# Loading U as packets of four consecutive nodes, and 21 instead of 26 opening turns of the identity

**Profiler page.** One profiled execution on the slowest core, in us unless ns is written; L12 is line 12 of the kernel. 1 busy time (PEld: TensorE's weight loads), 2 busy tenths in 40 slices (PEclk: granted clock), 3 DMA queues, 4 the chain that ended last, 5 costly groups with the idle time before them and its releaser, 6 DMA issues.

```text
span 508.6 us, 11488 instructions
## 1 busy us (share of the span) xinstructions
PE 494.4 (97%) x3271; PEld 312.1 (61%) x3274; DVE 350.5 (69%) x949; ACT 271.0 (53%) x883; POOL 214.6 (42%) x189
## 2 busy tenths in 40 slices
PE   8989999999999999999999999999999999999993
PEld 7557564766657555675747566665656766575531
DVE  5758675677847775767847877577756778477626
ACT  6889453664627545564627555364436746275510
POOL 2224204185523924366331935347242755239300
PEclk9999999999999999999999999999999999999997
DMA  6999959999799988999699996999699995998031
GB/s 199 312 362 340 377 181 292 342 305 366 218 340 339 368 273 263 332 346 372 189 318 340 372 355 183 341 334 377 209 299 359 348 365 179 335 340 280 0 84 41
DMA packets 145104, 147.14 MB, mean 289 GB/s; under 512 B 54977, under 2 KB 104129, under 8 KB 145089
## 3 DMA queue, kind: packets, MB, share of 16 engines
q1 hardware_dynamic: 145088, 146.95, 89.6%
HBM read 142.74 MB, written 4.19 MB: 289 GB/s over the span
## 4 chain that ended last, share of the span: by engine, by line
PE 96%; ACT 2%; DVE 1%; issue 0%; POOL 0%; DVEq 0%; POOLq 0%
PE Y L788 45%; PE FB L738 25%; PE MB L765 20%; PE Y L703 1%; PE Y L705 1%; PE MB L775 1%; PE Y L679 1%; ACT A L426 1%; ACT K L439 1%; PE MB L689 0%; PE FB L689 0%; ACT L456 0%; PE FB L775 0%; ACT K L431 0%; DVE stats L611 0%
## 5 line engine op out<-in xcount | busy, mean ns | idle before, releaser
L788 PE MATMUL Y<-K,Z 128*64 128x512 f32 x1024 | 231.9, 598 | 0.0
L439 ACT ACTIVATE K<-MB 128x512 f32<-128x512 f32 (+3 forms) x285 | 147.6, 524 | 94.9 <-PE MB L765 93.2
L352 POOL TENSOR_TENSOR K<-K,A 128x512 f32<-128x512 f32 x96 | 122.0, 1277 | 138.8 <-DVE K L540 138.2
L540 DVE TENSOR_TENSOR FB<-FB,K 128x512 f32<-128x512 f32 (+1 forms) x224 | 126.9, 580 | 60.5 <-PE FB L738 58.2
L788 PEld LDWEIGHTS Y<-K,Z 128*64 128x64 f32 x1024 | 68.5, 136 | 124.1 <-issue 124.1
L765 PE MATMUL MB<-ident,K 128*128 128x128 f32 x960 | 140.4, 273 | 1.2 <-ACT K L439 1.0
L547 DVE CUSTOM_DVE_ANT_0 K<-FB,A 128x512 f32<-128x512 f32 (+1 forms) x224 | 126.4, 575 | 7.7
L738 PE MATMUL FB<-ident,L 128*128 128x128 f32 x768 | 113.4, 275 | 0.3 <-DVE deg_parts L547 0.2
L765 PEld LDWEIGHTS MB<-ident,K 128*128 128x128 f32 x960 | 111.1, 140 | 3.0 <-issue 2.7
L738 PEld LDWEIGHTS FB<-ident,L 128*128 128x128 f32 x768 | 87.5, 140 | 27.2 <-issue 18.6
L540 DVE TENSOR_TENSOR K<-FB,K 128x512 f32<-128x512 f32 x96 | 66.0, 687 | 51.7 <-PE FB L738 51.6
(11 more groups left out here) (72 smaller groups left out, 208.9 us busy)
## 6 DMA issues: line engine op xcount, KB each, us to landing
K<-in_adj SPq DMA_DIRECT2D x80, 1024.0 KB, 8.9
L<-in_adj SPq DMA_DIRECT2D x96, 512.0 KB, 6.7
Z<-in_x SPq DMA_DIRECT2D x32, 128.0 KB, 6.9
HY<-in_x SPq DMA_DIRECT2D x8, 512.0 KB, 8.7
out<-HY SPq DMA_DIRECT2D x7, 512.0 KB, 4.9
out<-HY SPq DMA_DIRECT2D x1, 256.0 KB, 2.6
out<-HY SPq DMA_DIRECT2D x2, 128.0 KB, 2.1
K<-in_L_gnn_U SPq DMA_DIRECT2D x1, 128.0 KB, 3.2
```

The lines of the kernel that those rows point to most:

```text
L352: pool.tensor_tensor(K[:, I, S, t, :], K[:, I, S, t, :], A[:, a_at[n]:a_at[n + 1]], ALU.mult).then_inc(pool_joined, 1)
L439: act.activation(K[:, S, I, t, 0:P * w], MB[:, j % NMB, 0:P * w], ACT.Copy, accum_out=deg_parts[:, W * S + t, part:part + 1]).then_inc(mir ...
L540: dve.tensor_tensor(goal, bank, own, ALU.add).then_inc(add_done, 1)
L788: last = pe.matmul(Y[C * h:C * (h + 1), k, :], Z[:, W * R + t, :], K[:, R, 2 * k + h, t, :], start=(R == 0 and t == 0), stop=(R == NS - 1 ...
```

**Old kernel.**

| | before |
|---|---|
| median of 3 runs | 511.24 us (510.89 to 511.63) |
| the profiled execution | 510.39 us, span 508.6 us |
| TensorE busy (matmul) | 494.4 us, 97% |
| VectorE, ScalarE, GpSimd busy | 350.5, 271.0, 214.6 us |
| chain that ended last | PE 96%, ACT 2%, DVE 1% |
| DMA, mean over the span | 289 GB/s, 147.14 MB |
| load of U | 1 issue, 128 KB, 3.2 us from issue to landing |

**Computes.**

```python
x: (8, 2048, 64)   adj: (8, 2048, 2048)   U: (2048, 16)   w_scale: scalar      # all f32
Ws  = 0.5 * (adj + swapaxes(adj, -1, -2))
A   = sigmoid(U @ U.T)                        # one for all 8 graphs
K   = Ws * A
d   = rsqrt(maximum(K.sum(-1), 1e-12))
K   = K * d[:, :, None] * d[:, None, :]
out = layernorm(x + w_scale * einsum('bnm,bmc->bnc', K, x), axis=-1)
```

**Change tried.** The load of U puts the nodes 512c + 4p to 512c + 4p + 3 on partition p, where it had the nodes p, p + 128, p + 256 and p + 384 of each chunk. One packet is then four rows of U, 256 bytes, in place of one row, 64 bytes. A turned stack t thus holds the nodes 4p + t, and the eight copies from PSUM write it with a stride of four columns of bf16, so that UT has its columns in the order of the nodes again. All else that reads UT is as it was. WARM_UP goes from 26 to 21.

```diff
-    WARM_UP = 26
+    WARM_UP = 21
...
+        def in_stack(bank):
+            return bank.rearrange("r (t p) -> r t p", t=W)
+
+        def of_nodes(side, c):
+            return UT[:, side, columns_of(c)].rearrange("r (p t) -> r t p", t=W)
...
-            sp.dma_start(u_in, U.rearrange("(t p) r -> p t r", p=P)).then_inc(u_loaded, 16)
+            sp.dma_start(u_in.rearrange("p (c t) r -> p c (t r)", t=W),
+                         U.rearrange("(c p t) r -> p c (t r)", p=P, t=W)).then_inc(u_loaded, 16)
...
-                act.activation(UT[:, 1, columns_of(c)], stack_bank(STACKS.index((1, c))), ACT.Copy).then_inc(right_copied, 1)
+                act.activation(of_nodes(1, c), in_stack(stack_bank(STACKS.index((1, c)))), ACT.Copy).then_inc(right_copied, 1)
...
-                dve.tensor_copy(UT[:, 0, columns_of(c)], stack_bank(STACKS.index((0, c)))).then_inc(left_copied, 1)
+                dve.tensor_copy(of_nodes(0, c), in_stack(stack_bank(STACKS.index((0, c))))).then_inc(left_copied, 1)
```

**Estimate beforehand.** The prediction took TensorE, busy for 97% of the span, to bound the kernel. Stacks starting 0.5 to 0.6 us earlier, with most of that reaching the end, gave 511.2 - 0.5 = 510.7 us, range 509.8 to 511.6.

**After the run.** About level: a run takes 0.28% more time than it did.

The kernel takes 512.64 us (median of ten runs, 512.08 to 513.25) against 511.02 us for the kernel before, timed beside it. The ratio is 1.0028, with a 95% interval of 1.0019 to 1.0038: slower by 1.6 us, 0.3%. The profiled execution took 512.21 us, with a span of 510.4 us against 508.6.

A forecast was written before the change was run, and what follows sets the result against it.

The forecast's parts named there:

- the gain of the load and of the fewer turns: Before the first graph's turns: U lands 0.7 us earlier, five turns go (0.55 to 0.65 us); stacks start 0.5 to 0.6 us earlier.
- a shift at the start reaches the end: Behind the opening TensorE is nearly always busy, so most of the earlier start should reach the end: 0.5 us.
- The step that failed: In the copies behind the stacks (512 columns in 0.68 us), the 8-byte output stride was expected to cost little.
- The rival: Strided bf16 writes slow eight copies by 0.4 us each; two or three precede the logits, costing 1.0 us: 511.8 us; slower 0.09.

**Why the prediction was wrong.**

**The main cause.** ScalarE's four copies of the turned right factor from PSUM to SBUF write bf16 values 8 bytes apart. That takes 1.33 to 1.43 us a copy instead of 0.60. They stand in a row on ScalarE ahead of the first sigmoid; TensorE's logits wait for the sigmoids, and the first products with x wait for the last of them. From the start of TensorE's turns of the stacks to these products the kernel after needs 44.33 us where 42.19 were needed. With the stride left on ScalarE's copies alone it needs 44.37 us and the kernel takes 512.75 us, as much as after (512.64). With the stride on neither engine, which leaves the nodes out of order, it is 42.30 us and 510.16. VectorE's four copies slow down as much, but with the stride on them alone the kernel takes 510.76 us, against 511.12 before. The longer packets of U and the fewer turns of the identity cost nothing; they gain.

**Right in sign: the gain of the load and of the fewer turns.** I said that a packet of four rows would bring U in 0.7 us earlier, that the first stack would be ready near 5.4 us, and that the stacks would start 0.5 to 0.6 us earlier. U landed 0.94 us earlier (3.02 against 3.96), but VectorE's first step behind it took 0.58 us in place of 0.29, so the first stack was ready 0.66 us earlier, at 5.44 instead of 6.10. The 0.57 us by which the stacks began earlier in the one trace are partly luck: there the 21 turns took 4.09 us, but 4.74 in three other kernels with the same opening, whose stacks began at 6.28, no earlier than before (6.19). The medians show a gain all the same: with plain copies the kernel took 510.16 us against 511.12, ratio 0.9973 (0.9960 to 0.9985). How it divides between the packets and the five turns was not measured. I also read the rate of U's load too wide: 85 to 128 GB/s holds from 2.0 to 3.0 us, with 16 and 32 GB/s in the half microseconds on either side.

**Right: a shift at the start reaches the end.** In the traces of all eight kernels the span ends 460.1 to 460.5 us behind the start of the first products, whether these begin at 48.01 or at 53.32 us. The 1.57 us by which they are late in the kernel after come out as 1.8 us of span and 1.6 us in the median.

**The step that failed: "I expect the stride of 8 bytes in their output to cost little, since they read PSUM in order as before."** It put this term at nothing, and looked for the cost on the wrong side of the copy. With the columns put in order by the read of PSUM, which steps 512 bytes from value to value, and SBUF written without gaps, a copy took 0.60 us on ScalarE and 0.69 on VectorE as if there were none, and the kernel 510.44 us with the columns in their right order, ratio 0.9985 (0.9976 to 0.9995). Written with gaps of 8 bytes it took 1.31 us on VectorE, an extra 0.63, and an extra 0.7 to 0.8 on ScalarE. A page of the Trainium skill would have led to the same answer: "Advanced Engine Details and Errata", section "SBUF Cachelines", has 16-byte lines in SBUF and says that at least two hits on a line are needed to absorb the latency of the memory. Two of these values fall in 16 bytes, and the copy took about twice its time all the same; here the measurement differs from the page and decides.

**The rival was the right one, and sized too small.** The strongest way to end slower was named as slower strided writes, at 0.4 us a copy with two or three of them in a row, 1.0 us, for 511.8 us (its terms add up to 511.7). Each cost 0.6 to 0.8 us, and all four of ScalarE's are in a row. From the first copy to the first sigmoid ScalarE took 1.93 us before (7.28 to 9.21) and 4.50 after (6.62 to 11.12), 2.57 us more. Some 0.4 us of this was hidden, as 2.1 us are left at the first products. In the traces that less the 0.6 us of the earlier start gives 1.6 us. In the medians both halves are larger: the stride costs 2.5 us (512.64 against 510.16) and the rest gains 1.0. I gave slower a chance of 0.09 because I priced the strided write by a sentence and not by a row; no row of the kernel before has one.

**A theory after the result that fell too.** VectorE's first add of the first graph was late by 1.81 us, just as much as the end, and VectorE's copies had doubled as well, so I held VectorE for the cause. With the stride on VectorE alone that add still came at 14.65 us (13.09 before) and the kernel took 510.76 us, no slower than before. VectorE had idle time in which to catch up: from 15 to 48 us, while ScalarE does the sigmoids, it waited 5.8 us for TensorE's turns where it had waited 7.0 before. A delay that equals the loss is no proof of its cause.

**What to carry to other kernels.**

When a layout change moves a reordering into a copy from PSUM to SBUF, put the stride on the read and let the write be dense; in this kernel that turned 1.6 us of loss into 0.8 us of gain (510.44 against 511.28 us) with the same packets and the same result. Count how many such copies stand in a row on one engine ahead of the first thing that others wait for: here four of ScalarE's set the time, and four as slow on VectorE were made good later, but perhaps for some 0.6 us. To find which engine sets it, give the cost back on one engine at a time; the first late instruction does not tell, nor does the chain of the one trace, which here ran over VectorE's copies.

**What the runs showed of the hardware.**

A copy of 128x512 f32 from PSUM to bf16 in SBUF, by the distance between the values written:

| bytes from value to value | 2 | 4 | 8 | 16 | 32 |
|---|---|---|---|---|---|
| VectorE, us | 0.69 | 0.75 | 1.31 | 2.44 | 2.33 |
| ScalarE, us | 0.60 | 0.74 | 1.33 to 1.43 | 2.46 | 2.70 |

The 8 bytes are of the kernel after, the others of one kernel in which each of an engine's four copies had a stride of its own. Cost that doubles from 8 to 16 bytes and then stays fits an estimated price of about 5 ns for each 16 bytes of SBUF in which a value falls: 2.44 us / 512 = 4.8 ns for 16 bytes, and 1.31 / 256 = 5.1 ns a line for 8. At 4 bytes 128 lines would come to 0.6 us, about what the copy takes anyway. This agrees with the 16-byte lines of "Advanced Engine Details and Errata" (section "SBUF Cachelines") in the Trainium skill, but not with its two hits that absorb the latency. It is a fit to five points, and the number of rows of the pattern changes with the stride too, from one row to 16 of them. Short rows alone did not cost: the copies that read PSUM in 128 rows of four values took 0.60 and 0.69 us.

A wait of TensorE can cost more than its own length. In the kernel with a stride for each chunk TensorE stood idle for 2.96 us and took up work again at 14.07 us; from 14.2 to 17.4 us its granted clock read 0.50 (1.2 GHz), from 17.6 us on 1.00 (2.4 GHz) again, and a logits product of 512 columns took 0.63 us instead of 0.38. Behind a wait of 1.35 us in the kernel after the granted clock stayed at 1.00.

The opening turns of the identity do not keep one pace, and when they speed up is not the same in every execution. Windows of TensorE (us, busy us and instructions, granted clock, DMA share, GB/s), first of the kernel before, then of the kernel before with strided copies, which has the same 26 turns:

```profile
3.50:4.50 1.00, 1.00 (x7) 1.00 0.02 1
4.50:5.50 1.00, 1.00 (x10) 1.00 0.20 19
```

```profile
4.50:5.50 1.00, 1.00 (x7) 1.00 0.72 266
5.50:6.50 1.00, 1.00 (x6) 1.00 1.04 369
6.50:7.50 1.00, 1.00 (x9) 1.00 1.05 398
```

In one the pace is up between 4.5 and 5.5 us, in the other only after 6.5, while the granted clock reads 1.00 in every window. The same 26 turns so took 4.66 and 5.62 us, and 21 of them 4.09 to 4.74 us in six traces. That moves the start of the stacks by up to 1 us, so two single traces cannot be compared by it. Times of one kernel lie 1 to 2 us apart; whether this is the reason was not tested, as each kernel has one trace. What sets the moment stays open.
